# A graph network layer with attention on eight cores: engine queues ordered anew in middle and tail, and another opening

## The chip, the cores and the metric

The kernel runs on the 8 cores of one Trainium2 chip. The batch of 16 graphs is split so that each core computes two whole graphs; the cores don't talk to each other. The time is device microseconds of the slowest core. The profile is that of one execution, on its slowest core, core 0, if no other is named.

## The reference

x is 16 graphs of 512 nodes with 128 features, adj their 0/1 adjacency. Cut to what is computed:

```python
h = relu(bn1(conv1(x)))                    # pointwise convolution over the nodes
h = bn2(conv2(h))                          # 17 taps along the nodes, padding 8
x_conv = relu(h + x)
s = x @ w_se.T + b_se                      # 3 numbers for each node
A = exp(-(sq_i + sq_j - 2 s_i s_j)) * adj
x_nmp = A @ relu(x @ w_msg.T + b_msg)
gi = concat(x_conv, x_nmp) @ w_ih.T + b_ih;  gh = x @ w_hh.T + b_hh
r, z = sigmoid(gi_r + gh_r), sigmoid(gi_z + gh_z)
nn = tanh(gi_n + r * gh_n)
x = layernorm(x + (1 - z) * nn + z * x)    # "x1" below
zz = x @ W.T + bW                          # "z" of the attention below
e = leaky(ai(zz)_i + aj(zz)_j);  att = softmax(where(adj > 0, e, -9e15) with a sink column)
out = layernorm(x + att @ zz)
```

## The kernel before, in words

Each engine has a queue written out by hand: at the end of its block stands a list of calls, such as `exp_dist(1, 0)`, and each function waits on semaphores, issues its instructions and raises a semaphore. An engine takes its list strictly in order, so what stands behind a waiting call waits too. In `f(g, c)` g is the graph of the core (0 or 1) and c one of four chunks of 128 rows. In `f(k)` k is a part of `PARTS`: 0 is graph 0 as a whole, 1 and 2 are the halves of graph 1, 256 nodes each.

The stages, for each graph:

- *Opening.* `setup` and SyncE's list issue the transfers. `start_warm` runs six products of zeros on TensorE (`warm_up`, L1317), `conv1` (L1334) and `message` (L1345) need x and the first weights (`first_loaded`). `stay_warm` is four more products of zeros.
- *Convolution.* The 17 taps are split into even and odd nodes. `conv2_shared` takes sums of neighbouring taps that VectorE forms (`sum_taps`, L1001), `conv2_even` and `conv2_odd` the rest. Taps come as a near and a far group. Weights and data are split in a high and a low part, three products for one (L1145 to L1147). For graph 0 the shared part is in plain fp32 (`conv2_shared_plain`, L1360).
- *Distances.* GpSimd forms columns from the messages (`distance_columns`), TensorE turns them (`uv_turn`, L1172), ScalarE copies them out (`U_out`, `V_out`), `distances(g, c)` multiplies them (L1184) into two banks in turn, so that the distances of chunk c wait for `exp_dist` of chunk c-2; `mask_AT` multiplies by the adjacency, `aggregate` sums the messages.
- *Gates.* `hidden_gate`, `rz_sums`, `conv_rz`, `n_sum`, `conv_n` on TensorE; `r_gate`, `z_gate`, `z_gate_3`, `n_gate` on ScalarE; `n_hidden`, VectorE's `n_sum`, `n_times`, `y_sum` on VectorE, `x_times` on GpSimd.
- *Norm and z.* `y_turn`, `z_product`, statistics, a power of -0.5 on GpSimd (`norm_scale`, L373), `z_columns` (L850), `z_scaled`/`z_biased`, and `x1_out` (L622), which writes x1 of a part from the bank of its `y_turn`.
- *Attention.* `aj_everywhere` (L1280), `edges` (L985), `row_least`, `row_negative` on VectorE, `leaky` (L613), `exp_scores` (L561), `sink_exp` on ScalarE, `p_turn` (L1295) on TensorE, `p_out` (L579 on ScalarE, L909 on VectorE), `attention` (L1308), `second_sum` (L862) into `y2`, statistics, `out_scale` (L410) on GpSimd, `output` (L583 on ScalarE, L913 on VectorE), and the stores.

Waits that the prediction follows: `p_turn(g, c)` waits for its score and for x1 of all parts of its graph; `attention(1, c)` waits for all four `second_sum(0, ...)`; `second_sum(1, c)` waits for `output(0, c)`, since both graphs share `y2`:

```python
            def p_turn(g, c):
                i = C * g + c
                pe.wait_ge(s["p_done"], i + 1)
                for k in parts_of[g]:
                    pe.wait_ge(s[f"x1_done{k}"], 1)
...
            def second_sum(g, c):
...
                if g:
                    dve.wait_ge(s[f"out_done{g - 1}"], c + 1)
```

## Time and profile before

| what | us |
|---|---|
| median of the runs (85.98 to 86.01) | 85.99 |
| the profiled execution | 85.77 |
| its span on core 0, the slowest | 84.0 |
| spans of the eight cores | 82.5 to 84.0 |
| TensorE busy | 72.4 (86%) |
| VectorE busy | 51.7 (62%) |
| ScalarE busy | 47.5 (57%) |
| GpSimd busy | 32.9 (39%) |

The span is what the profile covers, from the first to the last instruction; the profiled execution takes 1.77 us more. Busy time of TensorE counts products whose ends are modelled. In rows in order of time, a number in brackets behind a row is the idle time of the engine ahead of it, with what ended it. PE is TensorE, DVE VectorE, ACT ScalarE, POOL GpSimd. fp32 products stand with two records each.

### The profile page before, as it was taken

Reading aid. Unit: us, or ns where it says so; the run is one execution under the profiler, and the core shown is the slowest. Engines: PE = TensorE matmul, PEld = TensorE weight load, DVE = VectorE, ACT = ScalarE, POOL = GpSimd, SP = SyncE. Lnnn points to the kernel's source line nnn. Section 1 sums busy time; section 2 is a strip of 40 time slices with the busy share of each in tenths; the row PEclk is TensorE's granted clock in tenths of the full one; section 3 lists DMA queues with packets and bytes.
Section 4 is the critical chain, followed back from the end, with each engine's and each line's share of the span. In section 5 each row is a group of like instructions: output and inputs, shape, how many; then the busy total and the mean of one; then the engine's idle time right before and its main releaser. Section 6 shows DMA issues by size and latency. Waiting matters only on the chain. (4 is left out here: it accounts for less than half of the span.)

```text
span 84.0 us, 1440 instructions; the slowest of 8 cores (82.5 to 84.0 us)
## 1 busy us (share of the span) xinstructions
PE 72.4 (86%) x404; PEld 54.2 (64%) x405; DVE 51.7 (62%) x171; ACT 47.5 (57%) x94; POOL 32.9 (39%) x64
## 2 busy tenths in 40 slices
PE   4849999989999995899999999999969889589700
PEld 1127777968874761444999946999848778387600
DVE  1001994699899390045787785081399796929980
ACT  2324696066460841578603478951995999799400
POOL 5052999995046198009304100000330623040360
PEclk9999999999999999999999999999999999999999
DMA  1999989999995000000000000000000000000134
GB/s 9 228 195 232 220 253 361 282 304 277 276 365 212 16 4 0 4 0 0 4 8 0 0 0 0 0 0 0 0 0 0 0 8 4 0 0 0 33 92 125
DMA packets 4647, 7.37 MB, mean 88 GB/s; under 512 B 416, under 2 KB 1952, under 8 KB 4640
## 3 DMA queue, kind: packets, MB, share of 16 engines
q1 hardware_dynamic: 4352, 7.15, 30.1%
q10 hardware_dynamic: 288, 0.14, 0.6%
q8 instruction: 3, 0.05, 0.2%
q14 instruction: 4, 0.03, 0.1%
HBM read 6.76 MB, written 0.52 MB: 87 GB/s over the span
## 5 line engine op out<-in xcount | busy, mean ns | idle before, releaser
L1145 PE MATMUL bank<-hh,wh 128*128 128x256 f32 x43 | 13.2, 308 | 0.0
L1146 PE MATMUL bank<-hl,wh 128*128 128x256 f32 x43 | 12.1, 281 | 0.0
L1147 PE MATMUL bank<-hh,wl 128*128 128x256 f32 x43 | 12.1, 281 | 0.0
L1308 PE MATMUL bank<-z,attention_space 128*128 128x128 f32 x64 | 8.2, 280 | 1.2 <-ACT attention_space L579 1.1
L1145 PEld LDWEIGHTS bank<-hh,wh 128*128 128x128 f32 x43 | 8.1, 188 | 1.5 <-issue 1.5
L1308 PEld LDWEIGHTS bank<-z,attention_space 128*128 128x128 f32 x64 | 7.6, 191 | 1.9 <-ACT attention_space L579 1.3
L363 POOL TENSOR_TENSOR x_part<-tz,xT 128x256 f32<-128x256 f32 (+1 forms) x3 | 2.8, 925 | 14.8 <-ACT tz L539 14.8
L1146 PEld LDWEIGHTS bank<-hl,wh 128*128 128x128 f32 x43 | 8.1, 189 | 0.2 <-issue 0.2
L1147 PEld LDWEIGHTS bank<-hh,wl 128*128 128x128 f32 x43 | 8.1, 189 | 0.0
L1247 PE MATMUL bank<-AT,msg 128*128 128x512 f32 x16 | 7.2, 592 | 0.0
L613 ACT ACTIVATE attention_space<-attention_space,z_att 128x512 f32<-128x512 f32 x8 | 5.7, 719 | 1.4 <-DVE amin L985 1.3
L787 DVE SCALAR_TENSOR_TENSOR q<-tr,ghb 128x256 f32<-128x256 f32 (+1 forms) x3 | 1.5, 512 | 7.3 <-ACT tr L523 7.3
L410 POOL TENSOR_TENSOR rstd<-var_eps,half_power 128x1 f32<-128x1 f32 (+1 forms) x5 | 3.3, 677 | 6.9 <-DVE var_eps L945 6.9
L492 ACT ACTIVATE E<-bank 128x512 f32<-128x512 f32 x8 | 4.4, 593 | 2.5 <-PE bank L1184 2.5
L561 ACT ACTIVATE attention_space<-attention_space,neg_max 128x512 f32<-128x512 f32 x8 | 5.7, 714 | 0.2 <-issue 0.2
L1001 DVE TENSOR_TENSOR attention_space<-attention_space 128x512 f32<-128x512 f32 x2 | 1.4, 688 | 7.0 <-DMA attention_space<-weights_dram 7.0
L1317 PE MATMUL bank<-blank 128*128 128x512 bf16 x12 | 4.4, 503 | 1.5 <-DVE blank L710 1.2
L373 POOL TENSOR_TENSOR rstd<-var_eps,half_power 128x2 f32<-128x2 f32 (+1 forms) x3 | 2.8, 933 | 6.8 <-DVE var_eps L832 6.7
L985 DVE CUSTOM_DVE_ANT_0 attention_space<-adj_in,bank 128x512 f32<-128x512 f32 x8 | 5.3, 679 | 0.2
L889 DVE TENSOR_TENSOR AT<-E,adjT 128x512 f32<-128x512 f32 x7 | 4.8, 692 | 0.3 <-ACT E L492 0.3
L1295 PE MATMUL bank<-ident,attention_space 128*128 128x128 f32 x32 | 4.6, 277 | 0.2
L1247 PEld LDWEIGHTS bank<-AT,msg 128*128 128x128 f32 x16 | 2.9, 190 | 2.9 <-issue 2.9
(142 smaller groups left out, 179.2 us busy)
## 6 DMA issues: line engine op xcount, KB each, us to landing
adjT<-adjT_dram SPq DMA_DIRECT2D x2, 1024.0 KB, 14.8
adj_in<-adj_dram SPq DMA_DIRECT2D x2, 1024.0 KB, 17.2
attention_space<-weights_dram SPq DMA_DIRECT2D x1, 576.0 KB, 8.6
xT<-xT_dram SPq DMA_DIRECT2D x2, 256.0 KB, 6.7
attention_space<-weights_dram SPq DMA_DIRECT2D x1, 512.0 KB, 6.5
gate_w<-weights_dram SPq DMA_DIRECT2D x1, 384.0 KB, 12.3
out_dram<-out_sb SPq DMA_DIRECT2D x1, 256.0 KB, 2.5
attention_space<-weights_dram SPq DMA_DIRECT2D x1, 192.0 KB, 12.0
```

The lines of the kernel that those rows point to most:

```text
L492: act.activation(E[:, c % 2, :], (B_A, B_B)[c % 2][:], ACT.Exp).then_inc(s["E_done"], 1)
L561: act.activation(scores[:, c, :], scores[:, c, :], ACT.Exp, bias=neg_max[:, c:c + 1], accum_out=row_sum[:, c:c + 1]).then_inc(s["p_done"], 1)
L613: act.activation(scores[:, c, :], ajm[:, c, :], ACT.Prelu, bias=z_att[:, c, AI:AI + 1], scale=-1.0, alpha=ALPHA).then_inc(s["e_done"], 1)
L889: dve.tensor_tensor(AT[:, c, :], E[:, c % 2, :], adjT[:, g, c, :], ALU.mult).then_inc(s[f"AT_done{c}"], 1)
L985: dve.tensor_tensor_reduce(out=ajm[:, c, :], in0=no_edge[:, g, c, :], in1=AJ_BANK[g][:], scale=1.0, scalar=3.0e38, op0=ALU.add, op1=ALU.mi ...
L1145: pe.matmul(out, w[0], r[0], start=start, stop=False)
L1146: pe.matmul(out, w[0], r[1], start=False, stop=False)
L1147: return pe.matmul(out, w[1], r[0], start=False, stop=stop)
L1247: last = pe.matmul(B_A[:], msg[:, c, :], AT[:, c, :], start=c == 0, stop=c == C - 1)
L1295: last = pe.transpose(chunk(P_BANK[g][c], m), scores[:, c, m * P:(m + 1) * P], ident[:])
L1308: last = pe.matmul(chunk(OUT_BANK[g][c], c), pT[:, c, m * P:(m + 1) * P], z[:, g, m, :], start=m == 0, stop=m == C - 1)
L1317: pe.matmul(bank[:], blank[:, 0:P], blank[:], start=True, stop=True)
```

## The change

- *Opening:* ten dummy products instead of six. The first weights are issued by ScalarE's queue ahead of `cols` and `rows`. The near taps come in two transfers, and their sums in three pieces instead of two.
- *Functions:* `x_times` goes from GpSimd to VectorE, as one fused operation, and `z_gate_3` goes away. `output(0, c)` goes from ScalarE to GpSimd, in the form without a shift, and `out_shift` goes away. `rz_sums` becomes `rz_hidden` and `rz_messages`. `p_turn(1, 2)` writes another bank. `keep_warm`, three dummy products in the tail, goes away.
- *Order:* on TensorE distances and gate products of graph 0, the halves of graph 1's gates, turns and attention of graph 1; on ScalarE above all `h_out(1)`, the gates, `p_out`, and `x1_out(2)`; on VectorE the adjacency masks, the gates, `edges` and `row_*` of graph 1 ahead of `second_sum(0, 1)`, and `p_out(1, 0)`, `p_out(1, 1)`; on GpSimd `distance_columns(1)` ahead of `edge_mask(1, 1)`.

```diff
-        P_BANK = [(B_C, B_D, B_C, B_D)] * (G - 1) + [(B_C, B_R, B_Z, B_A)]
+        P_BANK = [(B_C, B_D, B_C, B_D)] * (G - 1) + [(B_C, B_R, B_D, B_A)]
...
+        SUMMED = ((0, 2), (2, 4), (4, ODD))
...
             sp.dma_start(xT[:, 0, :], xT_dram[0]).then_inc(x_loaded[0], 16)
-            sp.dma_start(first[:, 0:FIRST - 1], w_dram[:, 0:FIRST - 1]).then_inc(first_loaded, 16)
-            sp.dma_start(raw_w[:, 0:FAR, :], taps[:, 0:FAR, :]).then_inc(taps_loaded[0], 16)
-            sp.dma_start(raw_w[:, FAR:HH, :], taps[:, FAR:HH, :]).then_inc(taps_loaded[1], 16)
+            sp.dma_start(raw_w[:, 0:NEAR, :], taps[:, 0:NEAR, :]).then_inc(taps_loaded[0], 16)
+            sp.dma_start(raw_w[:, NEAR:FAR, :], taps[:, NEAR:FAR, :]).then_inc(taps_loaded[1], 16)
+            sp.dma_start(raw_w[:, FAR:HH, :], taps[:, FAR:HH, :]).then_inc(taps_loaded[2], 16)
...
+            def output(g, c):
+                pool.wait_ge(s["rstd2_done"], C * g + c + 1)
+                pool.tensor_scalar(out_sb[:, g, c, :], y2[:, c, :], mv2[:, c, 0:1], rstd2[:, c:c + 1],
+                                   ALU.subtract, ALU.mult).then_inc(s[f"out_done{g}"], 1)
...
+            distance_columns(1)
             edge_mask(1, 1)
-            distance_columns(1)
...
             out_scale(0, 0, 4)
+            output(0, 0)
+            output(0, 1)
+            output(0, 2)
+            output(0, 3)
...
             def setup():
+                act.dma_start(first[:, 0:FIRST - 1], w_dram[:, 0:FIRST - 1]).then_inc(first_loaded, 16)
                 act.dma_start(cols[:], cols_dram).then_inc(cols_loaded, 16)
...
             r_gate(0)
+            z_gate(0)
             exp_dist(1, 0)
+            n_gate(0)
             exp_dist(1, 1)
-            z_gate(0)
-            z_gate_3(0)
-            n_gate(0)
...
             z_gate(1)
             r_gate(1)
-            z_gate_3(1)
+            n_gate(1)
+            z_gate(2)
             r_gate(2)
-            z_gate(2)
-            n_gate(1)
-            z_gate_3(2)
+            p_out(0, 0)
             n_gate(2)
-            exp_scores(0, 3)
             p_out(0, 1)
-            p_out(0, 0)
             p_out(0, 2)
             p_out(0, 3)
             z_scaled(1)
             x1_out(1)
-            x1_out(2)
+            z_scaled(2)
             leaky(1, 0)
             leaky(1, 1)
-            z_scaled(2)
             exp_scores(1, 0)
             exp_scores(1, 1)
             leaky(1, 2)
-            p_out(1, 0)
             leaky(1, 3)
-            p_out(1, 1)
             exp_scores(1, 2)
             sink_exp(1)
             exp_scores(1, 3)
-            output(0, 0)
-            output(0, 1)
+            x1_out(2)
             p_out(1, 3)
-            output(0, 2)
-            output(0, 3)
...
             n_hidden(1)
             n_sum(1)
+            x_times(1)
+            n_times(1)
             n_hidden(2)
+            y_sum(1)
             n_sum(2)
-            n_times(1)
-            y_sum(1)
+            x_times(2)
+            norm_stats(1)
             n_times(2)
             y_sum(2)
-            norm_stats(1)
...
             edges(1, 0)
             edges(1, 1)
-            out_moments(0, 0)
             row_least(1, 0)
             row_least(1, 1)
-            second_sum(0, 1)
             row_negative(1, 0)
-            second_sum(0, 2)
             row_negative(1, 1)
-            out_stats(0, 1)
-            out_stats(0, 2)
-            out_moments(0, 1)
-            second_sum(0, 3)
-            out_moments(0, 2)
             edges(1, 2)
             edges(1, 3)
             row_least(1, 2)
+            row_least(1, 3)
+            row_negative(1, 2)
+            row_negative(1, 3)
+            second_sum(0, 1)
+            second_sum(0, 2)
+            p_out(1, 0)
+            out_stats(0, 1)
+            out_stats(0, 2)
+            p_out(1, 1)
+            second_sum(0, 3)
             out_stats(0, 3)
-            row_negative(1, 2)
+            out_moments(0, 0)
+            out_moments(0, 1)
+            out_moments(0, 2)
+            p_out(1, 2)
             out_moments(0, 3)
-            row_least(1, 3)
             out_var(0, 0, 4)
-            row_negative(1, 3)
...
-            warm_up(B_HN, 6)
+            warm_up(B_HN, 10)
...
-            conv2_even(0, 0, 3)
             uv_turn(0)
-            conv2_even(0, 3, 6)
+            conv2_even(0, 0, 4)
             distances(0, 0)
             distances(0, 1)
-            conv2_even(0, 6, EVEN)
+            conv2_even(0, 4, 8)
             distances(0, 2)
-            conv2_odd(0, 0, 3)
+            conv2_even(0, 8, EVEN)
+            conv2_odd(0, 0, 2)
             distances(0, 3)
-            conv2_odd(0, 3, 6)
-            conv2_odd(0, 6, ODD)
+            conv2_odd(0, 2, ODD)
+            message(1, 1)
             aggregate(0)
-            message(1, 1)
             turn_W()
             hidden_gate(0)
-            rz_sums(0, (0,))
-            rz_sums(0, (1,))
+            rz_hidden(0, (0, 1))
+            conv_rz(0)
+            rz_messages(0, (0, 1))
             uv_turn(1)
-            conv_rz(0)
+            n_sum(0)
+            conv_n(0)
             distances(1, 0)
             distances(1, 1)
-            n_sum(0)
-            conv_n(0)
+            conv2_shared(1, 0, 1)
             distances(1, 2)
             distances(1, 3)
-            conv2_shared(1, 0, 3)
-            conv2_shared(1, 3, 6)
+            conv2_shared(1, 1, 6)
...
             conv_rz(1)
-            conv_rz(2)
             n_sum(1)
             conv_n(1)
+            conv_rz(2)
             n_sum(2)
             conv_n(2)
             p_turn(0, 0)
-            p_turn(0, 1)
             y_turn(1)
             z_product(1)
+            p_turn(0, 1)
             y_turn(2)
             z_product(2)
...
             attention(0, 0)
             aj_everywhere(1)
-            keep_warm(0)
             attention(0, 1)
             attention(0, 2)
             attention(0, 3)
             p_turn(1, 0)
             p_turn(1, 1)
             attention(1, 0)
+            p_turn(1, 2)
             attention(1, 1)
-            p_turn(1, 2)
             p_turn(1, 3)
```

## Rows read from the trace of the kernel before

**Rows 1.** Spans and granted clock of cores, two of eight.

```profile
core 0: 84.0 us, clock 0.999
core 1: 82.5 us, clock 0.984
```

**Rows 2.** Core 0 in order of time, opening: start, duration, engine, line, operation, count.

```profile
1.18 2.74 PE L1317 MATMUL bank<-blank 128*128 128x512 bf16 x6 [1.18 <-DVE blank L710]
...
5.27 2.08 PE L1334 MATMUL bank<-xT,first 128*128 128x512 f32 x2 [1.36 <-DMA first<-weights_dram]
...
8.14 0.69 DVE L1001 TENSOR_TENSOR attention_space<-attention_space 128x512 f32<-128x512 f32 x1 [6.95 <-DMA attention_space<-weights_dram]
...
8.81 1.03 PE L1317 MATMUL bank<-blank 128*128 128x512 bf16 x4
...
10.88 0.69 DVE L1001 TENSOR_TENSOR attention_space<-attention_space 128x512 f32<-128x512 f32 x1
```

**Rows 3.** Core 0, TensorE in order of time, middle.

```profile
18.26 0.73 PE L1184 MATMUL bank<-V,U 16*128 16x512 f32 x2 [0.23 <-ACT U L568]
...
33.84 0.60 PE L1172 MATMUL bank<-ident,uv 128*48 128x128 f32 x4 [1.14 <-issue]
...
36.74 1.13 PE L1388 MATMUL bank<-xn,gate_w 128*128 128x512 f32 x2
...
38.66 0.73 PE L1184 MATMUL bank<-V,U 16*128 16x512 f32 x2
```

**Rows 4.** Core 1, TensorE in order of time, one row of the middle, one of the end.

```profile
32.38 0.60 PE L1172 MATMUL bank<-ident,uv 128*48 128x128 f32 x4
...
75.77 2.05 PE L1308 MATMUL bank<-z,attention_space 128*128 128x128 f32 x16
```

**Rows 5.** Core 0, ScalarE in order of time, middle.

```profile
36.19 0.69 ACT L523 ACTIVATE tr<-bank,gru_half 128x512 f32<-128x512 f32 x1 [0.52 <-PE bank L1238]
...
39.56 0.72 ACT L546 ACTIVATE nn<-q,cols 128x512 f32<-128x512 f32 x1 [0.37 <-DVE q L796]
```

**Rows 6.** Core 0, VectorE in order of time, tail up to z.

```profile
63.46 0.42 DVE L813 TENSOR_TENSOR y<-x_part,nn 128x256 f32<-128x256 f32 x1
...
66.58 0.34 DVE L850 SCALAR_TENSOR_TENSOR z_att<-bank,rstd,att_const 128x2 f32<-128x2 f32 x2 [0.45 <-issue]
```

**Rows 7.** Core 0, ScalarE in order of time, scores of graph 1.

```profile
66.77 1.53 ACT L622 ACTIVATE x<-bank,shift,rstd 128x128 f32<-128x128 f32 x4
68.40 1.33 ACT L613 ACTIVATE attention_space<-attention_space,z_att 128x512 f32<-128x512 f32 x2
...
75.56 0.71 ACT L561 ACTIVATE attention_space<-attention_space,neg_max 128x512 f32<-128x512 f32 x1
```

**Rows 8.** Core 0, TensorE in order of time, tail.

```profile
71.30 1.37 PE L1295 MATMUL bank<-ident,attention_space 128*128 128x128 f32 x8
73.73 2.25 PE L1308 MATMUL bank<-z,attention_space 128*128 128x128 f32 x16 [1.06 <-ACT attention_space L579]
75.83 1.25 PE L1295 MATMUL bank<-ident,attention_space 128*128 128x128 f32 x8
```

**Rows 9.** Core 0, VectorE and GpSimd in order of time, tail.

```profile
70.32 0.73 POOL L402 TENSOR_TENSOR z<-z,rows 128x256 f32<-128x256 f32 x1 [2.62 <-ACT z L593]
...
74.02 1.02 POOL L410 TENSOR_TENSOR rstd<-var_eps,half_power 128x4 f32<-128x4 f32 x1 [2.97 <-DVE var_eps L945]
...
76.46 0.69 DVE L909 COPY attention_space<-bank 128x512 f32<-128x512 f32 x1
...
77.14 0.34 DVE L862 SCALAR_TENSOR_TENSOR y<-bank,rden,x 128x128 f32<-128x128 f32 x1
...
79.38 0.35 DVE L862 SCALAR_TENSOR_TENSOR y<-bank,rden,x 128x128 f32<-128x128 f32 x1
```

**Rows 10.** Core 1 in slices of 1 us: busy time of each engine, granted clock, DMA.

```profile
core 1: us, PE busy (x) PEld busy (x) DVE busy (x) ACT busy (x) POOL busy (x), PEclk, DMA share, GB/s
...
79.00:80.00 1.00, 0.00 (x0) 0.00 (x0) 0.93 (x5) 0.00 (x0) 0.80 (x2) 0.98 0.03 8
80.00:81.00 1.00, 0.00 (x0) 0.00 (x0) 0.21 (x1) 0.00 (x0) 0.00 (x0) 0.50 0.46 137
```

## What I predict for the changed kernel

> **What bounds the kernel now.** I read first the spans of the cores [rows 1]: the slowest core sets the time, and it is core 0 with 84.0 us. Then the busy totals (the table above): TensorE is busy for 72.4 us of them, the next engine for 51.7. So wherever TensorE has no gap the order of the others is free, and only its gaps and the stretches in which it works little can be won or lost. The listing in order of time then gives three stretches.
>
> *Opening, to about 11.6 us.* Six dummy products take 2.74 us, and the first real product comes at 5.27 [rows 2]. VectorE's queue holds the sum of the near taps first, which waits for its transfer until 8.14, so the messages behind it come later still, and the sum of the far taps starts only at 10.88, when the far transfer is in and the low near weights are written [rows 2]. From that sum on TensorE is dense.
>
> *Middle, to about 61 us.* Dense, with one gap of 1.14 us before the turn of graph 1's distance columns at 33.84 on core 0 [rows 3]. Its columns come from GpSimd, which first masks a chunk of adjacency. Core 1 shows no idle in front of the same turn at 32.38 [rows 4]: the gap is what core 0 has lost to its neighbours, 1.5 us of start between them.
>
> *Tail, from about 61 us.* Every engine waits for another in turn; this is where the change has to be followed wait by wait. All times below are core 0's, and where I say "now at", it is the order of the changed code filled in with core 0's durations.
>
> **The opening, part by part.** The first weights leave ScalarE's queue at 0.7 instead of SyncE's second place, and `cols` moves behind them, by the 0.45 us of one issue. The first product could so start some 0.5 us earlier; ten dummies at 0.43 us each fill the time until then, up to 5.5 us if the clock doesn't rise, less if it does. The clock: six dummies at 2.74 us are 1.2 GHz (512 columns in 0.43 us), four later ones in 1.03 us are 2.4 GHz [rows 2]. What that saves ahead of 8 us is idle again afterwards, since the far sum waits for the far transfer and for the near low weights. With messages moved out of the way of those weights the far sum starts at about 10.7: **0.15 to 0.2 us** gained. The near transfer in two parts only lets the messages, and GpSimd's distance columns behind them, go earlier, so the turn that is now ahead of the even taps is ready. With the wait of 0.23 us on U ahead of the first distances [rows 3] gone, all that is **0.45 us** gained at the end of graph 0's convolution; bounds 0 and 0.9 (the second if the far transfer lands earlier too, which no row promises: the bytes ahead of it are the same).
>
> **The middle.** GpSimd's columns now stand ahead of its adjacency mask, and their messages ahead of `aggregate(0)`: the 1.14 us gap goes. But the distances change places with `n_sum`/`conv_n`. Now: hidden gate, hidden parts, conv and message products end at 34.5; turn 0.4; n products 1.9 (36.74 to 38.66 [rows 3]), so n is done at 36.9; distances (1,0), (1,1) to 37.5; one tap; then distances(1,3) writes the bank that exp_dist(1,1) has to empty. ScalarE has U, V, r gate (36.19 before [rows 5]; 36.4 now, 0.5 after the turn and two copies of 0.6), z gate, exp_dist(1,0), and then `n_gate(0)`, which waits for q2: tanh ends at 37.05, two VectorE operations of 0.6 each, so the n gate starts at 38.4 (39.56 before [rows 5]) and exp_dist(1,1) ends at 39.6. TensorE idles for 0.2 us ahead of the one tap (for the z gate) and, after distances(1,2), from 38.6 to 39.65. Before, the n products covered those exponentials. Sum: -1.14, +1.25 of new waits, and 0.3 us for a third break between distances and taps (a single distance costs that much more than its share of a pair): about **+0.4 us**. With the opening **0.0 us** at the first graph's y; bounds -1.5 (gap gone and no new wait) and +0.9. `x_times` as one fused operation on VectorE costs it 0.42 us per half graph (like the y row of that size [rows 6]) and spares one activation of ScalarE and some 0.73 of GpSimd (as its sum of that size [rows 9]); for graph 0 it lies beside dense products. Splitting the gate products by kind changes no count of products: nothing.
>
> **The tail to z.** n_gate(1) comes earlier (its product is second now), but r_gate(2) now stands behind it, at 61.4 to 61.8. Behind r_gate(2) come n_hidden(2), then y_sum(1), then n_sum(2) on one queue. Half 1's y is done 0.5 us earlier, half 2's is done at 64.5 against 63.88 [rows 6], and the z columns end at 67.3 against 66.92 [rows 6]: `aj_everywhere(1)` **0.4 us later**, at 67.4. The dummy products behind it go, so attention(0,1) is 0.5 us earlier, and nobody needs that.
>
> **The score chain.** The edges of graph 1 are all four taken in a row, so the exponentials no longer wait for VectorE. ScalarE, which loses copies and outputs, starts leaky(1,0) at 68.8 (it has x1_out(1) and z_scaled(2) ahead of it) and is then dense: four leaky of 0.61 to 0.62, four exponentials of 0.71, the sink 0.18 (starts to starts): the last score starts at 73.6, 2.0 us before the 75.56 of now [rows 7]. Then comes **the step that decides**. `x1_out(2)` is moved behind exp_scores(1,3): two of the four activations that take 1.53 [rows 7], so 0.76, done at 75.05. But `p_turn` waits for x1 of *all* parts of its graph, though the new bank of p_turn(1,2) no longer needs it. So p_turn(1,0), at 71.30 now [rows 8], can't start before **75.1**. Queued behind it on TensorE: all of graph 1's turns and products. The copies of three of the four are now on VectorE, ahead of second_sum(0,3), and attention(1,0) waits for that sum.
>
> From 75.1: copy at +0.63 (75.83 to 76.46 [rows 8, 9]), so 75.75; copy 0.62, two statistics 0.45, copy(1,1) 0.6, second_sum(0,3) 0.35: 77.8. attention(1,0) 0.87, p_turn(1,2) 0.43 with 0.2 until it is seen: VectorE's copy(1,2) runs 79.3 to 80.0, and moments and variance behind it until 80.3. Now GpSimd: 0.3 lag and 1.02 for the power [rows 9]: 81.65. Then output(0,0), which GpSimd takes over from ScalarE. No row has it; bounds 0.35 and 0.73 (half and whole of the 128x256 sum [rows 9]), I take 0.5: 82.2. second_sum(1,0) must wait for it, since it overwrites y2; it stands at 77.14 in the profile of before [rows 9]: **+5.1 us**. From there to the end the queue is as before: 6.86 us to the end of the span. TensorE alone would have attention(1,3) finished at 82.1 and second_sum(1,3) at 82.2 against 79.38 [rows 9], +2.8, so it is covered.
>
> GPSIMD Engine Reference, Engine selection, in the Trainium skill, would keep elementwise work on a tile on VectorE and puts GpSimd at about twice its time for two inputs. The trace agrees for the size it has, 0.73 against 0.42 us [rows 6, 9]; by that rule the four outputs are in the wrong place, and x_times in the right one.
>
> **TensorE's clock.** In the new order TensorE idles from 69.6 to 72.1 (attention(0,3) waits for second_sum(0,1), behind twelve VectorE operations), from 73.0 to 75.1 and from 76.0 to 77.8: 1.8 us of work in 8.2. The longest gap of the tail before is 1.06 us [rows 8], without a fall. Core 1's last products end at 77.8 [rows 4], and 2.2 us later it is granted half the clock (0.98 in the slice from 79 us, 0.50 from 80 us [rows 10]). As the slowest of eight cores counts, I take it that on that one the clock is at 1.2 GHz from 77.8: attention(1,0) +0.87, p_turn(1,2) +0.43: **+1.3 us** on the chain above. Bounds 0 and 2.3 (if it stays low to the end, TensorE's 4.35 us become 8.7, and it, not VectorE, is last: 86.5 for the last product).
>
> TensorE: Matmul & The Clock Gate, in the Trainium skill, warns in its closing table of idle gaps between bursts, yet of ones longer than any single gap here; read so, the clock would hold, and that is my first rival.
>
> **Sum.** Span 84.0 + 0.0 (opening and middle) + 5.1 (chain through x1, copies, GpSimd) + 1.3 (clock) = 90.4. The profiled execution took 85.77, 1.77 more than its span, and lies 0.22 under the median of the runs, 85.99. So 90.4 + 1.77 + 0.22 = **92.4 us**.
>
> **Rivals.**
> 1. *The clock holds.* For it: no fall within a run so far, and there are two short bursts between the gaps. Against: core 1's fall. Then 89.1 of span, 91.1 us.
> 2. *The y2 wait is hidden.* GpSimd's outputs or VectorE's queue are shorter than I have them, and the products of TensorE at full clock come last: +2.8, 88.8 us. Against: variance, power and output in a row are 1.5 us for certain.
> 3. *Within 2%.* Opening and middle give their full 1.5, VectorE's copies turn out beside other work, and the four turns follow each other with nothing but TensorE's own time: 75.05 - 1.5 + 1.3 + 4.3 to the last product is 79.2, what it is now: 86.0 us.
> 4. *Faster.* It needs x1_out(2) done by 71.3, where p_turn(1,0) stands now; then the scores' 2.0 us and the middle's 1.1 both arrive: 82.9 us. Mechanism and place are the same wait; from a done-time of x1 under some 72 us it turns to a gain. Against it: ScalarE's queue alone puts 5.5 us of leaky and exponentials ahead.
>
> **Chances.** Forecast 0.50, rival 1 0.25, rival 2 0.12, rival 3 0.08, rival 4 0.05. A measurement of this kernel tells about 2% from no change: faster 0.05, within 0.08, slower 0.87. The range takes the forecast with its clock bound, and rivals 1 and 2: 88.5 to 93.6.
>
> **What would show it.** In the profile after: an idle of TensorE of 1 us near 39 that ends with exp_dist(1,1); p_turn(1,0) released by x1_out(2) on ScalarE near 75; the last score near 74; second_sum(1,0) released by GpSimd's output; products of attention(1,0) 0.22 us apart at half clock, 0.11 at full. The prediction is wrong if p_turn(1,0) starts well before 75 or if TensorE shows no idle over 1.5 us in the tail; and it is too high by 1.3 if the last 10 us show full clock.

## The result, and the profile after

The changed kernel takes **98.75 us** (median of 11 runs, 97.92 to 99.63) where the kernel before took 86.05 in the same session: ratio **1.146** (1.141 to 1.151). In some executions the cores of one die run at a lower granted clock; the ratios, and the losses worked out from them below, leave such executions out, the medians don't. Forecast were 92.4 us with a range of 88.5 to 93.6. The sign was right, and the waits of the tail came where they were forecast. Two steps ahead of the tail were wrong, and in the tail two sizes and the share of one cause. The profiled execution took 97.92 us, its slowest core 96.1. The page's second part, in 40 slices of 2.4 us, shows the first surprise: TensorE's granted clock falls twice, not once.

```profile
PE   5995769999999999499999999996797038699400
...
PEclk9999999999999999855799999999999965556997
```

Core 0 after, opening: TensorE in order of time, then a row of GpSimd and one of ScalarE (they answer to [rows 2]):

```profile
1.18 4.45 PE L1312 MATMUL bank<-blank 128*128 128x512 bf16 x10 [1.18 <-DVE blank L692]
5.42 1.34 PE L1325 MATMUL bank<-xT,first 128*128 128x512 f32 x2
...
10.15 2.08 PE L1352 MATMUL bank<-h,attention_space 128*128 128x256 f32 x8 [1.62 <-ACT h L465]
13.10 2.09 PE L1352 MATMUL bank<-h,attention_space 128*128 128x256 f32 x8 [0.87 <-DVE attention_space L986]
...
7.30 0.24 POOL L285 TENSOR_SCALAR bn_tmp<-cols 128x2 f32<-128x2 f32 x1 [5.24 <-DMA cols<-columns_dram]
...
9.32 0.78 ACT L465 ACTIVATE h<-bank,bn_shift,bn_scale 128x512 f32<-128x512 f32 x1 [4.56 <-POOL bn_shift L294]
```

The real products start in time, but their results lie unused: `h` now waits for `bn_shift`, which waits for `cols`. The 8.5 KB of `cols` stand behind `first` on ScalarE's queue and are there at 7.3.

Middle, core 0 (it answers to [rows 3]), then slices of 2 us, core 0 and core 3. A line of a slice gives its start and end, its length, TensorE's busy time with the number of products, the granted clock, and what the DMA did:

```profile
38.64 0.35 PE L1129 MATMUL bank<-hh,wh 128*128 128x256 f32 x1 [0.29 <-ACT tz L532]
...
40.75 0.76 PE L1168 MATMUL bank<-V,U 16*128 16x512 f32 x1 [1.09 <-ACT E L492]
...
42.03 0.41 PE L1131 MATMUL bank<-hh,wl 128*128 128x256 f32 x1
42.25 0.41 PE L1129 MATMUL bank<-hh,wh 128*128 128x256 f32 x1
...
46.73 0.74 PE L1250 MATMUL bank<-ident,y 128*128 128x128 f32 x4
```

```profile
40.00:42.00 2.00, 1.25 (x3) 0.55 0.00 0
42.00:44.00 2.00, 2.00 (x12) 0.50 0.02 4
44.00:46.00 2.00, 2.00 (x11) 0.50 0.00 0
46.00:48.00 2.00, 2.00 (x15) 0.75 0.03 8
```

```profile
40.00:42.00 2.00, 1.25 (x8) 1.00 0.00 0
42.00:44.00 2.00, 2.00 (x19) 1.00 0.02 4
```

The wait for exp_dist(1,1) (L492) is the 1 us that was forecast. Behind it core 0's taps come 0.21 us apart instead of 0.12, and `y_turn(0)` (L1250) starts at 46.73 instead of 42.65. Core 3, with the same wait, keeps its clock and turns y at 44.10. The other seven turn it between 45.4 and 46.8.

Tail, core 0: TensorE, then ScalarE, VectorE and GpSimd (they answer to [rows 7 to 9]):

```profile
76.67 1.13 PE L1303 MATMUL bank<-z,attention_space 128*128 128x128 f32 x8 [2.69 <-DVE y L852]
79.42 1.94 PE L1290 MATMUL bank<-ident,attention_space 128*128 128x128 f32 x8 [1.62 <-ACT attention_space L555]
82.63 2.05 PE L1303 MATMUL bank<-z,attention_space 128*128 128x128 f32 x8 [1.26 <-DVE y L852]
```

```profile
77.73 0.71 ACT L555 ACTIVATE attention_space<-attention_space,neg_max 128x512 f32<-128x512 f32 x1
...
78.44 0.78 ACT L613 ACTIVATE x<-bank,shift,rstd 128x128 f32<-128x128 f32 x2
...
85.56 0.69 DVE L899 COPY attention_space<-bank 128x512 f32<-128x512 f32 x1 [2.54 <-PE bank L1290]
...
88.83 0.35 DVE L852 SCALAR_TENSOR_TENSOR y<-bank,rden,x 128x128 f32<-128x128 f32 x1 [1.63 <-POOL out_sb L408]
...
86.77 1.02 POOL L403 TENSOR_TENSOR rstd<-var_eps,half_power 128x4 f32<-128x4 f32 x1 [13.02 <-DVE var_eps L935]
87.89 3.14 POOL L408 TENSOR_SCALAR out_sb<-y,mv,rstd 128x128 f32<-128x128 f32 x4
...
92.52 1.27 DVE L903 TENSOR_SCALAR out_sb<-y,mv,rstd 128x128 f32<-128x128 f32 x4
```

Subtract the 4.1 us by which y(0) is late, and the waits are those of the forecast: x1_out(2) (L613) ends at 79.2, p_turn(1,0) starts behind it at 79.42, which is 75.3 (75.1 forecast). The row names the exponential (L555) as what ended the wait, but that was done at 78.44; x1_out(2), the next on ScalarE, is the other thing that p_turn waits for. second_sum(1,0) waits for GpSimd's output until 88.83, which is 84.75 (83.5 forecast, with the clock's term). So core 0's loss of 12.1 us of span is 4.1 up to y(0) and 8.0 behind it.

### The profile page after: what moved, and what is told of

It reads as the page before. It is cut to its first block, busy times and chain, and to the rows that moved or that the text cites. A ratio compares the mean times of both kernels' runs of the same rounds, so it can differ in the third digit from the quotient of the medians.

```text
span 96.1 us, 1428 instructions; the slowest of 8 cores (93.4 to 96.1 us)
## 1 busy us (share of the span) xinstructions
PE 77.8 (81%) x406; PEld 59.8 (62%) x406; DVE 52.5 (55%) x169; ACT 43.2 (45%) x85; POOL 34.2 (36%) x65
## 4 chain that ended last, share of the span: by engine, by line
PE 56%; DVE 11%; issue 10%; POOL 7%; DMA 6%; ACT 5%; POOLq 1%; ACTq 1%; DVEq 0%
PE bank L1129 8%; PE bank L1130 7%; PE bank L1131 7%; PE bank L1240 7%; DMA cols<-columns_dram 6%; PE bank L1220 4%; POOL out_sb L408 3%; PE bank L1303 3%; PE bank L1290 3%; PE bank L1230 3%; PE bank L1168 2%; PE bank L1352 2%; POOL rstd L403 2%; PE bank L1262 2%; ACT tr L523 2%
## 5 line engine op out<-in xcount | busy, mean ns | idle before, releaser
L1129 PE MATMUL bank<-hh,wh 128*128 128x256 f32 x43 | 14.4, 334 | 0.3 <-ACT tz L532 0.3
L1303 PE MATMUL bank<-z,attention_space 128*128 128x128 f32 x64 | 10.2, 316 | 4.0 <-DVE y L852 4.0
L1130 PE MATMUL bank<-hl,wh 128*128 128x256 f32 x43 | 13.2, 306 | 0.0
L1131 PE MATMUL bank<-hh,wl 128*128 128x256 f32 x43 | 13.2, 306 | 0.0
L1303 PEld LDWEIGHTS bank<-z,attention_space 128*128 128x128 f32 x64 | 9.5, 229 | 4.5 <-issue 4.5
L1130 PEld LDWEIGHTS bank<-hl,wh 128*128 128x128 f32 x43 | 9.3, 215 | 0.2 <-issue 0.2
L573 ACT ACTIVATE attention_space<-bank 128x512 f32<-128x512 f32 x5 | 2.9, 596 | 10.7 <-PE bank L1290 10.7
L1290 PE MATMUL bank<-ident,attention_space 128*128 128x128 f32 x32 | 6.3, 347 | 1.6 <-ACT attention_space L555 1.6
L1290 PEld LDWEIGHTS bank<-ident,attention_space 128*128 128x128 f32 x32 | 5.2, 183 | 1.9 <-ACT attention_space L555 1.8
L1352 PE MATMUL bank<-h,attention_space 128*128 128x256 f32 x16 | 4.2, 401 | 2.5 <-ACT h L465 1.6
L492 ACT ACTIVATE E<-bank 128x512 f32<-128x512 f32 x8 | 4.5, 593 | 3.6 <-PE bank L1168 2.3
L555 ACT ACTIVATE attention_space<-attention_space,neg_max 128x512 f32<-128x512 f32 x8 | 5.7, 709 | 0.0
```

What stands on the lines that cost most here:

```text
L555: act.activation(scores[:, c, :], scores[:, c, :], ACT.Exp, bias=neg_max[:, c:c + 1], accum_out=row_sum[:, c:c + 1]).then_inc(s["p_done"], 1)
L1129: pe.matmul(out, w[0], r[0], start=start, stop=False)
L1130: pe.matmul(out, w[0], r[1], start=False, stop=False)
L1131: return pe.matmul(out, w[1], r[0], start=False, stop=stop)
L1290: last = pe.transpose(chunk(P_BANK[g][c], m), scores[:, c, m * P:(m + 1) * P], ident[:])
L1303: last = pe.matmul(chunk(OUT_BANK[g][c], c), pT[:, c, m * P:(m + 1) * P], z[:, g, m, :], start=m == 0, stop=m == C - 1)
```

## The experiments

Each kernel stands beside the kernel before, run on the same chip. The loss is worked out from the ratio: (ratio - 1) times the time of before. By the same sum the change itself loses 12.6 us.

| kernel | median us | before | ratio (95%) | loss us |
|---|---|---|---|---|
| b_open | 87.44 | 86.17 | 1.013 (1.009 to 1.018) | 1.1 |
| c_near | 85.87 | 86.17 | 0.997 (0.992 to 1.003) | -0.2 |
| b_middle | 89.23 | 86.17 | 1.037 (1.031 to 1.044) | 3.2 |
| m_warm | 86.91 | 85.44 | 1.015 (1.007 to 1.023) | 1.3 |
| m_exp | 87.05 | 85.44 | 1.018 (1.011 to 1.025) | 1.6 |
| b_tail | 93.71 | 86.17 | 1.088 (1.085 to 1.090) | 7.6 |
| t_warm | 91.16 | 85.44 | 1.066 (1.061 to 1.071) | 5.7 |
| t_vec | 90.02 | 85.44 | 1.055 (1.049 to 1.060) | 4.7 |
| t_x1 | 91.03 | 86.15 | 1.056 (1.047 to 1.065) | 4.8 |
| t_vx | 87.20 | 86.15 | 1.010 (1.005 to 1.014) | 0.8 |
| a_mend | 86.91 | 86.19 | 1.009 (1.006 to 1.013) | 0.8 |
| a_mend_warm | 87.32 | 86.19 | 1.011 (1.005 to 1.016) | 0.9 |
| w_cols | 85.88 | 86.15 | 0.998 (0.994 to 1.002) | -0.2 |
| w_both | 85.80 | 86.15 | 0.997 (0.992 to 1.002) | -0.3 |
| a_cols | 98.30 | 85.5 | 1.148 (1.138 to 1.159) | 12.7 |
| a_mid | 99.96 | 85.5 | 1.170 (1.155 to 1.184) | 14.5 |
| a_x1 | 96.89 | 85.5 | 1.121 (1.110 to 1.132) | 10.3 |
| a_three | 98.91 | 85.5 | 1.135 (1.124 to 1.146) | 11.5 |

### First try: single edits undone in the changed kernel

```
a_cols   -act.dma_start(first...); act.dma_start(cols...)
         +act.dma_start(cols...); act.dma_start(first...)
a_mid    TensorE: n_sum(0), conv_n(0) behind distances(1,0), distances(1,1)
a_x1     ScalarE: -x1_out(2) behind exp_scores(1, 3)     +x1_out(2) ahead of z_scaled(2)
a_three  all three
```

> The changed kernel with one edit: ScalarE's queue issues cols, then the first weights, then rows (in the changed kernel the first weights go ahead of cols). Theory A: in the changed kernel cols lands at 7.2 us instead of 4.9, h_out starts at 9.3 instead of 7.4, and the 1.45 us that core 0 is late at graph 0's aggregation come from that alone. So cols lands near 4.9 again, h_out starts at 7.4 or earlier, the aggregation starts 1.2 to 1.6 us earlier, and the time falls from 98.75 to about 97.4 us (ratio to the changed kernel 0.985). Rival B: the loss of the opening is the near transfer in two parts and the far sum behind it; then cols lands earlier and the aggregation does not move by more than 0.3 us: 98.5 us.

> The changed kernel with one edit: TensorE takes distances(1,0) and (1,1) ahead of n_sum(0) and conv_n(0) again, so these cover the exponentials. Theory A: the wait of 1.1 us for exp_dist(1,1) goes, TensorE's clock no longer falls near 40 us (0.50 to 0.55 for some 5 us on core 0), and y_turn(0) comes 3 to 4 us earlier on the cores that were slowed: 95.5 us. Rival B: the clock falls anyway, since TensorE's work there is distances and turns; then only the wait goes: 97.7 us. Rival C: the tail is bound by something that does not follow: no change, 98.7 us.

> The changed kernel with one edit: x1_out(2) back ahead of z_scaled(2) on ScalarE. Theory A (the step I called decisive): p_turn(1,0) then starts behind its own score, 3 to 4 us earlier (near 76 instead of 79.4), attention(1,0) then waits for second_sum(0,3) behind the copies on VectorE, near 78.5, and with shorter idle the clock holds in the tail: together 5 to 7 us, 92.5 us. Rival B: attention(1,0) and second_sum(1,0) are bound by VectorE's order and by GpSimd's outputs, not by x1; then under 2 us: 97 us.

> The changed kernel with all three edits (cols first, distances ahead of the n products, x1_out(2) early). Theory A: the three costs add, 1.4 + 3.3 + 6 = 10.7: 88.0 us; what is left over the kernel before (about 2 us) is GpSimd's four outputs in front of second_sum(1, c). Rival B: without them the new order is better than the old one: 85 us or less.

Theory A missed in all four. Only a_x1 gave something back for certain, 2.3 of the 12.6 us, near its rival B. a_cols changed nothing, a_mid made it worse by some 2 us, and the ratio of a_three overlaps with that of the change. a_cols only trades places: `cols` is early, but on four of the eight cores (1, 3, 4 and 7) `first` is now late and the first product starts near 7 us. Core 4, its slowest:

```profile
7.01 1.13 PE L1325 MATMUL bank<-xT,first 128*128 128x512 f32 x2 [1.39 <-DMA first<-weights_dram]
```

a_mid has two waits of over 1 us where the change had one, since ScalarE's order hadn't changed with TensorE's. Core 0:

```profile
37.48 0.69 PE L1168 MATMUL bank<-V,U 16*128 16x512 f32 x2 [1.33 <-ACT U L562]
...
42.26 0.46 PE L1168 MATMUL bank<-V,U 16*128 16x512 f32 x1 [1.40 <-ACT E L492]
```

a_three shows that such halves don't add up. So the next kernels start from the kernel before and take over one stage whole.

### Each stage alone

> The kernel before with the opening of the change alone: first weights on ScalarE's queue ahead of the batch norms' columns, near taps in two transfers, three sums, ten dummy products; middle and tail as before. Theory A (the columns, queued behind the first weights, come some 2.3 us later, so GpSimd's norm chain and h_out are late and the plain products of the convolution start late): the far sum's products near 12.4 us where they were at 10.9, everything behind 1.4 us later, 87.4 us. Theory B (the late columns are made up for later, since the middle of core 0 has a wait of 1.1 us for ScalarE of its own): 86.0 us. If my prediction's opening had been right: 85.5 us.

> The kernel before with the middle of the change alone (products of the gates split and ordered anew, ScalarE's h_out(1) and message_relu(1) earlier, exp_dist(1,0) and (1,1) behind z_gate(0) and n_gate(0), distance_columns(1) ahead of the mask, x_times on VectorE); opening and tail as before. Theory A (the wait for exp_dist(1,1) brings TensorE's clock down wherever it stands): the idle microsecond ahead of distances(1,3), then products 0.21 us apart for some microseconds on most cores, y_turn(0) 2.5 to 3 us later than before, 88.7 us. Theory B (the clock fell only because the late opening or ScalarE's lateness made the waits longer): no fall, y_turn(0) within 0.5 us of before, 86.0 us.

> The kernel before with the tail of the change alone (all scores ahead of the second sums on VectorE, x1_out(2) behind the last exponential, outputs of sample 0 on GpSimd, copies of p on VectorE, no dummies in the tail); opening and middle as before. Theory A (the tail is what my prediction said it was, 5 us at second_sum(1,0) and 1.3 us of the clock, and the rest came from opening and middle): 92.5 us. Theory B (the tail is worth more, since the clock falls from the attention on): 94 us or more. Theory C (the tail is dear only behind a late middle): 89 us or less.

1.1, 3.2 and 7.6 us: together 11.9 of the 12.6 of the change, so the stages nearly add up. Theory A holds for opening and middle; the tail lies between its theories A and B (93.7 us, against 92.5 and 94). The middle alone turns y(0) at 44.1 to 45.7 over its cores, against 41.2 to 42.7 before, with the clock low on all eight. The tail is worth 7.6 and not the 6.4 of the forecast.

### Opening

```
c_near: b_open with
-act.dma_start(first[:, 0:FIRST - 1], ...)      (ahead of cols on ScalarE's queue)
+sp.dma_start(first[:, 0:FIRST - 1], ...)       (behind x on SyncE's, as before)
```

> The same opening, but the first weights stay on SyncE's queue behind x and the columns stay first on ScalarE's queue; near taps in two transfers, three sums and ten dummy products stay. Theory A (only the queue move costs): the columns land near 4.9 us again, 0 to 0.5 us faster than before, 85.7 us. Theory B (the split transfer or the ten dummies also cost): 86.8 us or more, with the wait for the sums or for h at the end of the dummies.

Between b_open and c_near lies only the queue of `first`, and with it the whole loss: 1.1 and -0.2 us. Without it the split transfer, the three sums and ten dummies are worth nothing that can be told from zero (0.992 to 1.003). On core 0 b_open's plain products wait 1.98 for `h` and start at 10.15; c_near's start at 8.74 and wait 0.80 for the far sum. On b_open's two slowest cores, 4 and 7, the wait for `h` is longer (3.16 and 2.41 us), and behind it the clock falls to 0.50 for some microseconds, so a part of the 1.1 us is the clock. Core 0 of b_open, its core 4 with a slice, then core 0 of c_near:

```profile
10.15 2.23 PE L1366 MATMUL bank<-h,attention_space 128*128 128x256 f32 x8 [1.98 <-ACT h L468]
```

```profile
10.66 5.50 PE L1366 MATMUL bank<-h,attention_space 128*128 128x256 f32 x16 [3.16 <-ACT h L468]
...
12.00:14.00 2.00, 2.00 (x6) 0.50 1.02 342
```

```profile
8.74 2.10 PE L1366 MATMUL bank<-h,attention_space 128*128 128x256 f32 x8 [0.17 <-DVE attention_space L1005]
11.63 2.08 PE L1366 MATMUL bank<-h,attention_space 128*128 128x256 f32 x8 [0.80 <-DVE attention_space L1005]
```

### Middle

```
m_warm: b_middle, TensorE           m_exp: b_middle, ScalarE
 distances(1, 2)                     exp_dist(1, 0)
+warm_up(B_C, 4)                    -n_gate(0)
 distances(1, 3)                     exp_dist(1, 1)
                                    +n_gate(0)
```

> The kernel before with the change's middle (the one that took 89.2 us), and four dummy products on TensorE between distances(1,2) and distances(1,3), where it waits 1.09 us for exp_dist(1,1); they read a blank tile and write a bank that nobody reads. Theory A (the wait itself costs about what the old gap cost, and the rest is the clock that falls behind it, 30 products 0.095 us slower): the granted clock stays at 1.00 behind 39 us, y_turn(0) near 42.9, 86.3 us. Theory B (the clock falls for another reason, such as the load on the chip at that point, or ScalarE is what is late): it falls all the same, 89 us.

> The kernel before with the change's middle, but with n_gate(0) and exp_dist(1,1) swapped on ScalarE, so that the exponential comes first. Theory A (the wait of TensorE is for the place of exp_dist(1,1) behind n_gate(0) alone): distances(1,3) starts 38.5 and not 39.7, the idle time ahead of it under 0.4 us, no fall of the clock, y(0) 0.6 us later but still ahead of y_turn(0): 85.3 us. Theory B (the exponential would wait for U, V or the distances anyway, or y(0) becomes the wait): idle time of 1 us there or ahead of y_turn(0), clock falls again, 88 us or more.

Core 0 of b_middle, then core 0 of m_warm: distances(1,3), y_turn(0) and a slice between them.

```profile
39.69 0.76 PE L1175 MATMUL bank<-V,U 16*128 16x512 f32 x1 [1.09 <-ACT E L481]
...
45.66 0.88 PE L1257 MATMUL bank<-ident,y 128*128 128x128 f32 x4
...
40.00:42.00 2.00, 2.00 (x8) 0.50 0.00 0
```

```profile
39.03 0.46 PE L1175 MATMUL bank<-V,U 16*128 16x512 f32 x1
...
42.40 0.60 PE L1257 MATMUL bank<-ident,y 128*128 128x128 f32 x4
...
40.00:42.00 2.00, 2.00 (x19) 1.00 0.00 0
```

Four useless products inside the wait bring the loss from 3.2 to 1.3 us. distances(1,3) comes no earlier behind its neighbours (1.59 us behind distances(1,2) in both), but from 36 to 46 us the clock stays at 1.00 on all eight cores, and from distances(1,3) to y_turn(0) core 0 takes 3.37 instead of 5.97 us. Counted from the first product of aggregate(0), y(0) is turned after 19.8 to 20.9 us in b_middle and after 18.3 in m_warm, the same on all its cores. So the fall of the clock costs 1.5 to 2.6 us on a core and some 1.9 us of the kernel's time, and this is **shown**.

The swap takes the wait of 1.09 us away as theory A said, but the kernel doesn't come back to 85.3: it still loses 1.6 us. Two things are to be seen in its trace. On five cores the clock holds, and y(0) is turned 17.2 us after aggregate(0) begins, 1.1 less than in m_warm: that is the price of the wait alone. On three (0, 4 and 5) the clock falls near 39 us though the longest idle there is 0.29, and it takes 18.6 us. But the slowest core of this execution is core 3, whose clock held; its first weights came late, so that its first product started at 6.32. How much of the 1.6 us is the clock is thus not settled. Core 3's first product, then core 0's distances and slices:

```profile
6.32 2.07 PE L1334 MATMUL bank<-xT,first 128*128 128x512 f32 x2 [2.40 <-DMA first<-weights_dram]
```

```profile
37.25 0.35 PE L1136 MATMUL bank<-hh,wh 128*128 128x256 f32 x1 [0.29 <-ACT tz L521]
...
37.77 0.92 PE L1175 MATMUL bank<-V,U 16*128 16x512 f32 x2
```

```profile
38.00:40.00 2.00, 2.00 (x9) 0.71 0.00 0
40.00:42.00 2.00, 2.00 (x11) 0.50 0.00 0
42.00:44.00 2.00, 2.00 (x18) 0.94 0.03 8
```

What else differs there from before, the idle of 0.29 apart, is that both pairs of distance products (16 rows deep) now lie close together with one tap between them. Which of the two does it was not tried.

### Tail

```
t_warm: b_tail, TensorE                      t_x1: b_tail, ScalarE
+warm_up(B_C, 9)  ahead of attention(0, 3)   +x1_out(2)  ahead of z_scaled(2)
+warm_up(B_C, 7)  ahead of p_turn(1, 0)      -x1_out(2)  behind exp_scores(1, 3)
+warm_up(B_Z, 5)  ahead of attention(1, 0)
t_vec: b_tail, VectorE's order of before     t_vx: both
from second_sum(0, 0) to row_negative(1, 3)
```

> The kernel before with the change's tail (the one that took 93.7 us), and dummy products in three waits of TensorE: nine ahead of attention(0,3), seven ahead of p_turn(1,0), five ahead of attention(1,0). Theory A (the clock runs half from the last score on and stands on the way to second_sum(1,0), as p_turn(1,0), attention(1,0) and p_turn(1,2) lie between the score and out_var): the clock stays at 1.00, att(1,0) 0.9 us instead of 1.8, the copy of p (1,2) some 2 us earlier, 91.4 us. Theory B (VectorE's order and GpSimd's chain set the end whatever the clock): 93 us or more. Theory C (the clock falls all the same): 93.7 us.

> The kernel before with the change's tail, but VectorE's order of before from second_sum(0,0) to row_negative(1,3), so that the second sums of sample 0, their statistics and out_var(0) come before the last scores; the copies of p stay on VectorE, the outputs of sample 0 on GpSimd, x1_out(2) behind the last exponential. Theory A (the loss is the y2 waits and the chain out_var, power, output that second_sum(1,0) waits for): no wait ahead of attention(0,3), outputs done by 79, last exponential 2 us later again, second_sum(1,0) near 80.5, 89.5 us. Theory B (x1_out(2) and the copies on VectorE are what costs): 92 us or more.

> The kernel before with the change's tail (93.7 us), x1_out(2) back ahead of z_scaled(2) on ScalarE. Theory A (two things hold p_turn(1,0): x1_out(2), and attention(0,3) ahead of it on TensorE, which waits for second_sum(0,1) behind all the scores on VectorE): p_turn(1,0) moves from 75.1 only to 73.1, right behind attention(0,3), and the end 2 to 3 us, 91.2 us. Theory B (x1_out(2) alone delays the tail): 88 us.

> The same tail with both: VectorE's order of before up to row_negative(1,3) (this alone took 90.0 us) and x1_out(2) back ahead of z_scaled(2); outputs of sample 0 stay on GpSimd, copies of p (1,0) and (1,1) on VectorE, no dummies, one denominator for three chunks. Theory A (order on VectorE and place of x1_out(2) are the whole loss, the clock falls only behind the five idle microseconds that they make): p_turn(1,0) near 71, no fall of the clock worth 0.5 us, 86 us. Theory B (the GpSimd outputs and the copies on VectorE cost by themselves): 88 us or more.

These make a square: loss 7.6 as it is, 4.7 with VectorE's order of before, 4.8 with x1_out(2) in its place of before, 0.8 with both (87.2 us, between its two theories). Each is worth some 3 us alone, and both together 6.8. In t_x1 attention(0,3) still waits for the second sums behind the scores, with p_turn(1,0) queued behind it; in t_vec only 0.27 us of that wait is left, and p_turn(1,0) waits all the same, for x1_out(2). Core 6 of t_x1, then core 7 of t_vec:

```profile
72.84 1.13 PE L1298 MATMUL bank<-z,attention_space 128*128 128x128 f32 x8 [2.62 <-DVE y L860]
73.81 1.04 PE L1285 MATMUL bank<-ident,attention_space 128*128 128x128 f32 x8
```

```profile
68.68 1.13 PE L1298 MATMUL bank<-z,attention_space 128*128 128x128 f32 x8 [0.27 <-DVE y L860]
74.78 1.94 PE L1285 MATMUL bank<-ident,attention_space 128*128 128x128 f32 x8 [4.97 <-ACT attention_space L569]
```

The two orders also share the gain of the scores. From `aj_everywhere(1)` to the last exponential it takes 8.6 us before (66.98 to 75.56 on core 0), 7.1 in t_vec and 6.2 in b_tail: 0.9 of the 2.4 us come from taking all edges in a row, and 1.5 are there without it, with ScalarE's copies and outputs gone and x1_out(2) put off. Core 7 of t_vec, then core 5 of b_tail, its slowest, with the turns that follow:

```profile
65.97 0.65 PE L1268 MATMUL bank<-ident,z_att 128*128 128x128 f32 x4
...
73.09 0.70 ACT L569 ACTIVATE attention_space<-attention_space,neg_max 128x512 f32<-128x512 f32 x1
```

```profile
67.19 0.65 PE L1268 MATMUL bank<-ident,z_att 128*128 128x128 f32 x4
...
73.38 0.70 ACT L569 ACTIVATE attention_space<-attention_space,neg_max 128x512 f32<-128x512 f32 x1
...
75.07 1.94 PE L1285 MATMUL bank<-ident,attention_space 128*128 128x128 f32 x8 [1.94 <-ACT attention_space L569]
```

t_warm keeps the clock at 1.00 for as long as TensorE has products, and brings the loss from 7.6 to 5.7: the clock is 1.9 us of it. Its two turns on core 0:

```profile
73.84 1.07 PE L1285 MATMUL bank<-ident,attention_space 128*128 128x128 f32 x8 [0.44 <-issue]
```

What the dummies can't move is GpSimd's chain: on core 2 the variance of graph 0 is done at 80.4, and second_sum(1,0) starts at 82.62. The outputs were never put back on ScalarE by themselves, so what GpSimd costs alone is not shown; in t_vx, where they stay on GpSimd and are done before second_sum(1,0) needs them, the whole tail loses 0.8 us.

### The whole, mended

```
a_mend: the changed kernel with
 first on SyncE's queue behind x         n_gate(0) behind exp_dist(1, 1)
 VectorE's order of before up to         x1_out(2) ahead of z_scaled(2)
 row_negative(1, 3)
a_mend_warm: and +warm_up(B_C, 2) ahead of distances(1, 3),
 +warm_up(B_Z, 7) ahead of attention(1, 0)
```

> The changed kernel with four repairs and all the rest kept: first weights back on SyncE's queue behind x, n_gate(0) and exp_dist(1,1) swapped, VectorE's order of before up to row_negative(1,3), x1_out(2) back ahead of z_scaled(2). Theory A (these four places are the whole loss, and the parts add up): 0 for the opening, 1.6 for the middle and 1.0 for the tail over the kernel before, 88.5 us, against 98.7 us of the change. Theory B (the stages make each other worse): 90 us or more.

> The same, with two dummy products between distances(1,2) and distances(1,3) and seven between p_turn(1,1) and attention(1,0), where TensorE waits 1.8 us for the copies of p. Theory A (what is left of the loss is the clock that falls at 39 us and at 75 us): 1.0 on all cores, 86.0 us. Theory B (what is left is the order itself): as without dummies, 88 us or more.

Four moved places take the changed kernel from 98.7 to 86.9 us, 0.8 above the kernel before: so these four hold nearly the whole loss. It is 1.6 better than the 88.5 that the parts added up to, and why was not looked into. The dummies on top gave nothing: 87.3, between its two theories.

### Could one beat the kernel before?

```
w_cols: before, GpSimd: distance_columns(1) ahead of edge_mask(1, 1)
w_both: that and c_near's opening
```

> The kernel before with one edit of the change alone: distance_columns(1) ahead of edge_mask(1,1) on GpSimd. Theory A (on four cores uv_turn(1) waits 1.1 us for the columns, which stand behind a 2.2 us mask that waits for its adjacency): y_turn(0) at 41.2 on all cores instead of 41.2 to 42.7, 84.5 us. Theory B (the wait only moves: mask or product AT(1,1) on GpSimd come late and hold aggregate(1) or x_times(0)): 85.4 us, no change.

> That edit together with the opening whose first weights stay on SyncE's queue (near taps in two transfers, three sums, ten dummies; it was no faster alone, 85.9 us against 86.2). Theory A (the opening gains 0.3 us that the wait on GpSimd hid): 84.2 us. Theory B (the opening is worth nothing): as the edit alone, 84.5 us.

The gap of [rows 3] is gone in w_cols: its core 5 has no idle of TensorE between 26 and 46 us. But that core turns y(0) at 42.5, for it began its dense stretch later, and it sets the time: spans of 82.8 to 83.9 where before had 82.5 to 84.0. Both kernels are the same as before within 0.8%. So theory B of w_cols holds, and no version here beats the kernel before for certain.

## Why the prediction was wrong

- **Opening: failed.** The step said that the first weights' move brings the first product forward and `cols` goes back "by the 0.45 us of one issue". The issue was priced, not the landing, and nobody who waits for `cols` was followed. `cols` came at 7.3 instead of 4.9, and the norm chain, h and the plain products followed. Forecast -0.45, measured +1.1 (b_open); c_near pins it to that one move.
- **Middle, the wait: right.** Idle of 1.09 us ahead of distances(1,3) at 40.75, released by exp_dist(1,1), and 0.29 ahead of the tap. Without the clock's fall y(0) comes 0.25 us earlier on core 0 (m_warm, 42.40 against 42.65) and 0.5 later on the slowest core (43.2), forecast 0.4 later.
- **Middle, the clock: missed.** I had the clock only as a term of the tail and let the new wait cost its own length, without a reason given. With the clock's fall it costs 1.9 us more (b_middle against m_warm). The only gap of that length in the middle before, 1.14 us [rows 3], has no fall behind it, so that one row was no ground to leave the term out.
- **Scores and x1_out(2): the wait right, its weight wrong.** p_turn(1,0) behind x1_out(2), at 75.07 on core 5 of b_tail, 75.1 forecast. But it is not "the step that decides": back in its place it gives 2.8 of 7.6 us (t_x1), and VectorE's order, which I had only as the wait of attention(0,3), is as heavy (2.9, t_vec). So rival 4 names a condition that isn't enough: with x1_out(2) early the tail still loses 4.8 us, and with VectorE's order too it gains nothing (t_vx). That the last score comes early I put to the edges; they are 0.9 us of it, and 1.5 are there without them, so that time came out for a reason that holds for less than half of it.
- **GpSimd's output: size off.** 0.78 us each (3.14 for four), above my 0.5 and above the upper bound 0.73 too, and second_sum(1,0) starts 0.94 behind the start of the first.
- **Clock in the tail: right in kind, low in size.** Forecast 1.3 within 0 to 2.3, measured 1.9. It falls before p_turn(1,0), so the first two turns (1.94 instead of 1.07) are slow too, not only attention(1,0) and p_turn(1,2). Tail in all: 6.4 forecast, 7.6 measured.
- **The rule for rival 1.** Rival 1, the clock holds, failed: it fell behind 1.09 us in the middle, and in the tail of the change with no gap over 2.7. TensorE: Matmul & The Clock Gate, Why this matters for your kernels, in the Trainium skill, warns in its table of idle gaps longer than these. The traces differ from what was read out of it.
- **The rule for the outputs.** VectorE's four of the same shape take 1.27 us, GpSimd's 3.14, and second_sum(1,0) waits for the first of them. GPSIMD Engine Reference, Engine selection, in the Trainium skill, would not put them on GpSimd, and the trace agrees. For operations with one input it calls GpSimd "roughly line-rate"; these outputs read one tile and two columns, and take 2.5 times as long as on VectorE, so here the measured size decides.

The sum was short by 5.7 us against the profiled span (90.4, 96.1): 4.1 of it ahead of the tail, 1.6 in it. Of these, 1.25 lie up to second_sum(1,0), above all the slow first turns (0.5) and GpSimd's output (0.4), and 0.4 behind it: from there to the end of the span it is 7.3 us, where I had left the 6.86 of before.

## What to carry to other kernels

Before a transfer is moved ahead of another on a queue, follow who waits for the one that is pushed back, to its landing and not to its issue. In a dense stretch a new wait of a microsecond on TensorE is to be priced with a fall of the clock behind it, as a case with a chance of its own; a few dummy products in the wait tell the two apart. When one wait is named as the one that decides, ask what stands behind it on every queue: here a second order of the same weight did. To find what a large change costs, take over one stage whole into the old kernel: single edits undone in the new one gave little or made it worse, and did not add up.

## What the runs showed of the hardware

- 8.5 KB behind 129.5 KB on ScalarE's queue took 5.4 to 6.6 us from issue to landing over the eight cores of the changed kernel, 3.0 to 4.1 when they were first on it (before). The 129.5 KB took 3.2 to 4.3 when ahead of them (changed kernel) and 3.9 to 6.0 behind (a_cols).
- In the middle the clock fell to 0.50 for 3 to 7 us behind 1.09 us of idle (all cores of b_middle), and on three cores of m_exp behind 0.29. It did not fall behind 1.14 us at 33.84 [rows 3], nor on core 3 of the changed kernel with the same wait as core 0. In the tail of t_x1 cores 0 and 5 have the same wait of 2.62 us; behind it two turns and attention(1,0) run slowly on core 0 (1.49 and 2.05 us) and at full rate on core 5 (1.04 and 1.13). So the length of one idle does not decide it.
- A product of 128x256 comes every 0.12 us at the high clock and every 0.21 at the low one. A wait of 1.1 us cost 3.7 on five cores of b_middle, with the clock's fall (20.9 us from aggregate(0) to y(0), against 17.2 on m_exp's cores without the wait and the fall).
